# One set-up order exchanged for another on TensorE, ScalarE and VectorE, in an adjacency-attention layer on eight cores

### What is the reference?

```python
# h [8192, 256], adj [8192, 8192], S = 128, D_INNER = 512
Wh = h @ W
e = Wh @ a_src + (Wh @ a_dst).T                  # two scores, one for each row, one for each column
e = jnp.where(e > 0, e, 0.2 * e)
attn = softmax(jnp.where(adj > 0, e, -9e15), axis=1)
h_attn = attn @ Wh
B, C, dt = jnp.split(Wh @ W_bcdt + b_bcdt, 3, axis=1)
Asm = softmax(dt + A[None, :], axis=1)
ab = Asm * B @ abp_w + abp_b
hs = Wh * ab
h_part, z = jnp.split(hs @ W_hz + b_hz, 2, axis=1)
hs = (h_part * silu(z) + h_part * D) @ out_w + out_b
hs = hs * (1.0 + C @ cp_w + cp_b)
# a gate on [h_attn, hs], an enhanced Wh, and two layer norms follow
```

### What was edited?

Only the order of jobs changes, on three engines; no job's work does. On TensorE dt of group 0 is transposed right behind the constants (it came after B of group 0), both B products follow, and "abp" of group 0 comes ahead of the score rows of group 0. On ScalarE the copy of dt of group 0 goes ahead of the high part of B's weights, and the copy of B of group 1 goes between the two casts of `W_hz`. On VectorE the scores are dealt out by single tiles instead of by loads of four: 2 tiles, the row maximum, B's low weights, 3 tiles, the first shares, and so on; by the last low part of `h0` of group 0, 9 tiles are done instead of 8, and the low parts of group 1 come after 16 and 18 tiles instead of 12.

```diff
-JOBS = [("wh", 0), ("wh", 1), ("wd", 0), ("dt", 0), ("wc", 0), ("b", 0), ("dt_turn", 0), ("dt", 1), ("b", 1), ("dt_turn", 1), ("a_turn", 0), ("sc", 0),
-        ("abp", 0), ("a_turn", 1), ("sc", 1), ("abp", 1), ("hz0", 0), ("hz1", 0), ("hz2", 0), ("hz3", 0),
+JOBS = [("wh", 0), ("wh", 1), ("wd", 0), ("dt", 0), ("wc", 0), ("dt_turn", 0), ("dt", 1), ("b", 0), ("b", 1), ("a_turn", 0), ("dt_turn", 1), ("abp", 0),
+        ("sc", 0), ("a_turn", 1), ("sc", 1), ("abp", 1), ("hz0", 0), ("hz1", 0), ("hz2", 0), ("hz3", 0),
...
-        dt(0), constants(), b_part(0), dt_turn(0), dt(1), b_part(1), dt_turn(1), a_turn(0), sc_rows(0), abp(0), a_turn(1), sc_rows(1), abp(1)
+        dt(0), constants(), dt_turn(0), dt(1), b_part(0), b_part(1), a_turn(0), dt_turn(1), abp(0), sc_rows(0), a_turn(1), sc_rows(1), abp(1)
...
-        high_bcdt(2 * S), wh_high(1, 0), wh_copy(1, 0), wd_copy(), wh_high(1, 1), wh_copy(1, 1), high_bcdt(0), dt_copy(0), c_high(), softmax(0), dt_copy(1)
-        b_copy(0), high_hz(0), high_hz(1), softmax(1), b_copy(1), row_copy(0), h0_high(0, 0), h0_high(0, 1), row_copy(1), z_silu(0, 0)
+        high_bcdt(2 * S), wh_high(1, 0), wh_copy(1, 0), wd_copy(), wh_high(1, 1), wh_copy(1, 1), dt_copy(0), high_bcdt(0), c_high(), softmax(0), dt_copy(1)
+        b_copy(0), high_hz(0), b_copy(1), high_hz(1), softmax(1), row_copy(0), h0_high(0, 0), h0_high(0, 1), row_copy(1), z_silu(0, 0)
...
-        def scores(*halves):
+        def scores(first_tile, end):
 
             dve.wait_ge(sem["wd"], 1)
-            for h in halves:
-                c = h // 2
-                dve.wait_ge(sem[f"in_x{h % SLOTS}"], 16 * (h // SLOTS + 1))
-                for k in range(HALF):
-                    n = h * HALF + k
-                    if n > 1:
-                        dve.wait_ge(sem["d_made"], n - 1)
-                    stt(out=junk[:, n % 2], in0=x_sb[:, c % X_SLOTS, h % 2 * HALF + k], scalar=1.0, in1=wd[:, :], op0=ALU.mult, op1=ALU.mult,
-                        accum_out=d_all[:, h * HALF + k:h * HALF + k + 1]).then_inc(sem["d_made"], 1)
+            for n in range(first_tile, end):
+                h, k = divmod(n, HALF)
+                if k == 0 or n == first_tile:
+                    dve.wait_ge(sem[f"in_x{h % SLOTS}"], 16 * (h // SLOTS + 1))
+                if n > 1:
+                    dve.wait_ge(sem["d_made"], n - 1)
+                stt(out=junk[:, n % 2], in0=x_sb[:, h // 2 % X_SLOTS, h % 2 * HALF + k], scalar=1.0, in1=wd[:, :], op0=ALU.mult, op1=ALU.mult,
+                    accum_out=d_all[:, n:n + 1]).then_inc(sem["d_made"], 1)
...
-        wh_low(1, 0), wh_low(1, 1), low_bcdt("b", 0), scores(0), maximum(0), scores(1), c_weights(), shares(0), maximum(1), low_hz(0), ab(0)
-        low_hz(1), shares(1), h0(0, 0), h0(0, 1), ab(1), h0_low(0, 0), h0_low(0, 1), h0(1, 0), scores(2), h0(1, 1), h0_low(1, 0), h0_low(1, 1)
-        scores(3), scores(4), scores(5), u_product(0, 0), scores(6), u_product(0, 1), scores(7), scores(8), u_product(0, 2), scores(9), scores(10)
-        u_product(0, 3), scores(11), scores(12), u_product(1, 0), scores(13), scores(14), u_product(1, 1), scores(15)
+        wh_low(1, 0), wh_low(1, 1), scores(0, 2), maximum(0), low_bcdt("b", 0), scores(2, 5), shares(0), c_weights(), scores(5, 8), ab(0), maximum(1)
+        low_hz(0), scores(8, 9), shares(1), low_hz(1), ab(1), h0(0, 0), h0(0, 1), h0_low(0, 0), h0_low(0, 1), h0(1, 0), scores(9, 11), h0(1, 1)
+        scores(11, 16), h0_low(1, 0), scores(16, 18), h0_low(1, 1), scores(18, 26), u_product(0, 0), scores(26, 31), u_product(0, 1), scores(31, 38)
+        u_product(0, 2), scores(38, 45), u_product(0, 3), scores(45, 53), u_product(1, 0), scores(53, 61), u_product(1, 1), scores(61, 64)
```

### What does the profiler show before the change?

How to read it: one execution, slowest core, us unless ns; L and a number is a source line. 1 busy time by engine, 2 the same in 40 slices (tenths; PEclk the granted TensorE clock), 3 DMA queues, 4 the chain that set the end, 5 groups by cost and what they waited for, 6 DMA issues and landing times.

```text
span 337.4 us, 6356 instructions; the slowest of 8 cores (332.8 to 337.4 us)
## 1 busy us (share of the span) xinstructions
PE 323.1 (96%) x2281; PEld 296.0 (88%) x2281; DVE 297.7 (88%) x544; ACT 227.2 (67%) x415; POOL 23.7 (7%) x47
## 2 busy tenths in 40 slices
PE   8989999999999999999979999999999999999990
PEld 7755885499999999999969999999999889989990
DVE  2589999899999999999959989999958778797986
ACT  3766653576667878786478687878835357599762
POOL 0000000000000000000000000000000415221233
PEclk9999999999999999999989999999999999999996
DMA  7998899999899999997999999893200000010001
GB/s 171 322 330 261 263 293 293 315 264 258 243 269 307 322 311 333 314 319 225 318 324 323 334 296 313 287 305 127 64 4 3 0 0 2 0 35 0 2 31 62
DMA packets 25509, 69.54 MB, mean 206 GB/s; under 512 B 2178, under 2 KB 15234, under 8 KB 21380
## 3 DMA queue, kind: packets, MB, share of 16 engines
q1 hardware_dynamic: 25476, 69.12, 65.4%
HBM read 68.05 MB, written 1.06 MB: 205 GB/s over the span
## 4 chain that ended last, share of the span: by engine, by line
PE 80%; ACT 7%; DMA 6%; DVE 3%; issue 2%; SPq 1%; POOL 0%; POOLq 0%; DVEq 0%; ACTq 0%
PE ps L793 16%; PE ps L789 15%; PE ps L790 15%; DMA ring_xt_slot<-xt_slices 6%; PE ps L407 4%; PE ps L130 3%; PE ps L131 3%; PE ps L132 3%; PE ps L1133 2%; PE ps L1132 2%; PE ps L1134 2%; ACT gate_v_raw L1229 2%; PE ps L1155 2%; PE ps L1157 2%; PE ps L1156 2%
## 5 line engine op out<-in xcount | busy, mean ns | idle before, releaser
L789 PE MATMUL ps<-ring_g_hi,ring_w_hi 128*128 128x258 f32 x504 | 123.7, 284 | 2.4 <-DVE ring_g_lo L910 2.4
L790 PE MATMUL ps<-ring_g_lo,ring_w_hi 128*128 128x256 f32 x504 | 123.0, 282 | 0.0
L789 PEld LDWEIGHTS ps<-ring_g_hi,ring_w_hi 128*128 128x128 f32 x504 | 95.5, 189 | 3.0 <-ACT ring_g_hi L824 2.6
L790 PEld LDWEIGHTS ps<-ring_g_lo,ring_w_hi 128*128 128x128 f32 x504 | 95.3, 189 | 0.2 <-issue 0.2
L830 ACT ACTIVATE ring_w_hi<-ring_m 128x1024 fp32r<-128x1024 f32 x64 | 67.8, 1059 | 30.6 <-DVE ring_m L898 26.7
L898 DVE SCALAR_TENSOR_TENSOR ring_m<-he,q_all,ring_adj 128x1024 f32<-128x1024 f32 x64 | 81.5, 1274 | 0.0
L904 DVE SCALAR_TENSOR_TENSOR ring_w_lo<-ring_m,ring_w_hi 128x1024 fp32r<-128x1024 f32 x64 | 77.7, 1214 | 1.9 <-ACT ring_w_hi L830 1.9
L793 PE MATMUL ps<-ring_g_hi,ring_w_lo 128*128 128x258 f32 x504 | 71.5, 284 | 0.0
L793 PEld LDWEIGHTS ps<-ring_g_hi,ring_w_lo 128*128 128x128 f32 x504 | 65.5, 191 | 0.0
L816 ACT ACTIVATE ring_x_in<-ring_x_in,f_all 128x256 f32<-128x256 f32 x64 | 32.0, 501 | 4.7 <-DMA ring_x_in<-x_chunks 4.7
L910 DVE TENSOR_TENSOR ring_g_lo<-ring_x_in,ring_g_hi 128x512 fp32r<-128x512 f32 x32 | 21.8, 681 | 4.2 <-ACT ring_g_hi L824 4.2
(11 more groups left out here) (216 smaller groups left out, 547.6 us busy)
## 6 DMA issues: line engine op xcount, KB each, us to landing
ring_adj<-adj_chunks SPq DMA_DIRECT2D x32, 1024.0 KB, 10.0
early_x_sb<-x_chunks SPq DMA_DIRECT2D x16, 512.0 KB, 10.3
ring_x_in<-x_chunks SPq DMA_DIRECT2D x32, 256.0 KB, 10.1
ring_xt_slot<-xt_slices SPq DMA_DIRECT2D x16, 512.0 KB, 12.2
early_xt_raw<-xt_own SPq DMA_DIRECT2D x4, 256.0 KB, 4.6
long_W_hz_raw<-W_hz SPq DMA_DIRECT2D x1, 1024.0 KB, 11.4
late_g_w_raw<-g_w SPq DMA_DIRECT2D x1, 1024.0 KB, 12.5
late_fe_w_raw<-fe_w SPq DMA_DIRECT2D x2, 512.0 KB, 10.8
```

The costliest lines, as they stand in the source:

```text
L789: nc.tensor.matmul(ps[:, s, 0:FE], w, g_hi[:, c % GC, k], start=begin, stop=False)
L790: nc.tensor.matmul(ps[:, s, 0:F], w, g_lo[:, c % GC, k], start=False, stop=False)
```

### How long did it take before?

| | |
|---|---|
| time, median of 3 runs | 340.44 us (339.84 to 340.86) |
| time of the profiled execution | 339.64 us |
| its span on the slowest core (core 4) | 337.4 us; the eight cores 332.8 to 337.4 us |
| granted TensorE clock, mean of a core | 0.986 to 0.994 |
| TensorE busy, whole span | 323.1 us (96%) |
| VectorE, ScalarE busy, whole span | 297.7 us (88%), 227.2 us (67%) |
| 17 to 31 us: TensorE, VectorE, ScalarE busy | 12.80, 12.62, 9.75 us of 14.00 |
| 31 to 53.3 us: TensorE, VectorE busy | 22.23, 21.19 us of 22.30 |
| 68 to 270 us: TensorE, VectorE busy | 199.62, 188.84 us of 202.00 |
| share of the span in the chain of waits, by engine | TensorE 80%, ScalarE 7%, DMA 6%, VectorE 3% |

### Did it help?

Change in run time: -0.59%.

The kernel after takes 337.45 us (median of 22 runs, on the chips where the kernel before had 340.15 us). The ratio is 0.9941, with a 95% interval of 0.9919 to 0.9964: faster by 0.4 to 0.8%. Timed once more, beside the kernel before on one chip, the same kernel gave 0.9959 (0.9924 to 0.9994). The ratios leave out slow runs (one half of the chip at a lower clock, or a time over 1.5% above the kernel's fastest), so they differ a little from the quotient of the medians, here 0.992.

What follows compares the result with a forecast made beforehand. TensorE was taken to bound the set-up from "hz" on, and the loop; "hz" would start 1.2 to 1.5 us earlier. Of some 1.4 us, 1.2 kept: 340.4 less 1.2 is 339.2 us, range 338.3 to 340.4.

Steps and rivals of the forecast that it cites:

- Main cause: Set-up, group 0: dt transposed earlier, so transposes start at 17.05 us and the row maximum at about 17.75, 1.5 us earlier.
- The start of the large products: End of the set-up's TensorE stretch: the "hz" products were forecast to start 1.2 to 1.5 us earlier.
- The count along TensorE: Set-up, job by job: `ab` of group 0 at about 23.0 us, second "abp" from 28.05, ending at 29.85 instead of 31.38.
- just enough: Ahead of "hz": VectorE's low parts of `h0` at about 29.75 and 30.4 us, in time for the first three matmuls.
- What follows: From "hz" to the loop: VectorE's filled waits of 0.67 and 0.44 us keep it ahead; 1.2 of some 1.4 us kept.
- from the set-up to the time: Whole kernel: 340.4 us less the 1.2 us kept from the set-up gives 339.2 us.
- The feared way to slower: Set-up: nearly full VectorE sets the "hz" start and group 1's low parts delay TensorE: 341.6 us; slower by over 0.3%, 0.07.

### Why was the prediction right in its mechanism and wrong in its time?

The prediction said that the kernel would be faster because dt of group 0 is transposed earlier, by 1.2 us, at 339.2 us and within 338.3 to 340.4. It was faster, and the early transposes are what the gain hangs on. But the measured median, 337.45 us, lies below the range. Below, "hz" is the large product with `W_hz`, "abp" the product with `abp_w` ahead of it, and a low part is what VectorE subtracts for the three fast matmuls.

**Main cause: right.** The set-up became 1.39 us shorter, 51.28 instead of 52.67 us between the first dt product and the loop, which is 0.41% of the time, and without the early transposes nothing is left of it. With this one move taken back (and the order on ScalarE and VectorE that it needs) the stretch took 52.66 us, as before, and the median core span was 333.6 us beside 333.6 for the kernel before (the stages behind the start of "hz" kept their 0.31 us, and "hz" started 0.30 us later than before). VectorE idled 2.04 us for the transposes and the softmax in that kernel, and 0.5 us in the one after (1.16 us in the kernel before), and its first low parts of the state `h0`, which "hz" needs, came 1.38 us later. Against the kernel before the gain came by TensorE: VectorE started those low parts at 14.63 us before and 14.60 after, counted from the first dt product, but before it was ahead, and the start of "hz" hung on TensorE's second "abp", which moved from 14.82 to 13.57 us.

**But it needs its partner.** With VectorE's old order and the new one on TensorE and ScalarE the time was 345.3 us, 2% above before; with VectorE's new order alone it was equal to before (ratio 1.0018, 0.9989 to 1.0047). Neither half of the change brings anything alone. VectorE's new order alone brought the first "abp" from 10.95 to 9.94 us, the early transposes brought it on to 8.55, and only the two together moved "hz". Which element of VectorE's order counts, the single tiles or the second maximum behind `ab`, and what ScalarE's new order is worth, was not taken apart.

**The start of the large products: a little too hopeful.** Forecast 1.2 to 1.5 us earlier, measured 1.08. The count along TensorE was good: first "abp" at 23.0 us on the clock of the profile before, 8.4 behind the first dt product, measured 8.55; second "abp" 28.05, or 13.4, measured 13.6. The prediction let TensorE set the start at 29.85, 15.2 us behind the first dt product, and VectorE follow "just enough"; measured was 15.53. In the trace VectorE's first low part of `h0` is what the start waits for: from the second "abp" to "hz" it took 1.94 instead of 1.79 us.

**What follows: undersized.** The prediction kept 1.2 of some 1.4 us and saw VectorE's filled waits only as what keeps it ahead. They bring 0.31 us of their own. The larger part, 0.22 us, was not in the sum: in the kernel before, the first product with `out_w` waited for a PSUM bank that VectorE read late. With the late scores by fours put back alone, the stages from "hz" to that product and from there to the loop took 22.04 and 14.04 us again, as before, instead of 21.80 and 13.95. That forecast and measured gain of the set-up, 1.2 and 1.39 us, are so close is in part luck: the start was forecast too early, and the later gain was missing.

**The failed step: from the set-up to the time.** The prediction took 340.4, the median of three runs, less the gain, and gave the result a range of 2.1 us. With the set-up's gain exactly right this sum gives 340.44 less 1.39, 339.05 us, inside the range. So the term that was wrong is the first, the 340.4 us as the level from which the kernel after starts. The metric is the slowest of eight cores, and which core is late, and by how much, varies by more than the gain. The kernel before had 340.15 us in 22 runs, but 338.3 us in both later sessions, and 338.3 less 1.39 is 336.9, the median of the kernel after in its second timing. The typical core moved far less than the time: the median core span of the kernel before was 333.45 us in its profile (time 339.64 us) and 333.6 and 333.7 us in the later sessions; that of the kernel after was 332.35 us in the 22 runs and 332.2 us in the second timing.

The profiles show two ways in which a core is late. In the profile before, core 4 was 4 us longer than most; in the loop TensorE stood still there for 2.4 us, for a low part:

```profile
L789 PE MATMUL ps<-ring_g_hi,ring_w_hi 128*128 128x258 f32 x504 | 123.7, 284 | 2.4 <-DVE ring_g_lo L910 2.4
```

The chain of waits leads from there to a transfer that took 19.02 us, from 150.84 us on, where half of the transfers of its kind landed within 12.2 us. In the profile after, the slowest core began late. Its chain of waits, 0 to 18 us:

```profile
1.18 5.68 DMA early_xt_raw<-xt_own
```

Its first dt product started at 17.92 us, where the median core started at 14.86. Why a transfer is late on one core and not on another stays open.

Of the 2.7 us between the medians of the first timing (340.15 and 337.45 us), 1.39 are the set-up's; the other 1.3 us belong to no stage of the kernel that a trace shows. The first ratio, 0.9941, would mean 2.0 us, but its interval, 1.2 to 2.8 us, holds 1.39; the second timing gave 0.9959, which is 1.39 of 338.3. No trace shows a second gain: from the first product of the loop on, the shortest of the eight cores took 265.95 us in both kernels.

**The feared way to slower: half right.** VectorE did become the one that sets the start, but at a cost of about 0.15 us. The low parts of group 1, dealt behind 16 and 18 tiles, held up nothing: the "hz" products to the first one with `out_w` took 21.80 us, 0.22 less than before.

### What carries over to other kernels?

Where two nearly full engines hand work to each other, count both in the new order, job by job, from the durations in the trace; the count was good to 0.2 us for each job here, and to 0.3 us for the start of the large product "hz", which hung on both engines. Where one engine sets a start and the other is ahead by less than the gain that is hoped for, the other will set it afterwards. Try the producer's job moved forward and the consumer's waits filled in the same edit: here each alone was worth nothing or cost 2%. To judge such a change, compare stages from a common event, which told 0.3 us apart, and the median of all cores' spans, which showed 1.2 to 1.5 us in 10 to 12 runs, where the slowest core's time took 22 runs for an interval 1.5 us wide. And do not take the level of so noisy a time from three runs.

### What did the runs show of the hardware that was not expected?

In the kernel with TensorE's and ScalarE's new order and VectorE's old one, TensorE stood still for 2.56 us ahead of the first "abp" on all eight cores, and on six of them its clock fell. On core 4 the last large product ahead of the hole started at 21.56 us, and eight transposes, the last done at 23.44, were all that came between; the granted clock read 1.00 from 22 to 25 us, 0.51 from 25 to 28, 0.50 from 28 to 31, the lower of the two levels (1.2 of 2.4 GHz), and 0.85 in the next 3 us. The four products behind the hole took 3.75 instead of 1.96 us there. Cores 0 and 6, with the same transposes and a hole of the same length, kept 1.00; no row tells why. The views of the cores (span, mean granted clock) of that kernel show both:

```profile
core 4: 337.6 us, clock 0.982
...
core 6: 334.7 us, clock 0.995
```

The Trainium skill, page "TensorE: Matmul & The Clock Gate", section "What's actually happening", has TensorE at 1.2 GHz when it has been idle and at 2.4 GHz when busy; the granted clock of 0.50 on core 4 agrees. To the start of the "hz" products the two cores that kept their clock lost 1.46 us against the kernel before, the other six 3.1 to 4.3 us, and the kernel's time was 345.3 us where the kernel before had 338.3.
